# Threshold attention layer: the mask of three of eight column tiles moves from TensorE to VectorE

### What is the reference?

```python
h = input
s1 = h @ a[:C, 0]
s2 = h @ a[C:, 0]
e = s1[:, :, None] + s2[:, None, :]
e = jnp.where(e > 0, e, ALPHA * e)          # ALPHA = 0.2
mask = adj[None, :, :] > THRESHOLD          # adj holds zeros and ones
att = jnp.where(mask, e, NEG_INF)
att = jax.nn.softmax(att, axis=2)
h_prime = jnp.einsum('bij,bjc->bic', att, h)
return jax.nn.elu(h_prime)
```

### What was edited?

Column tiles 0, 1 and 2 no longer get a masked score tile. TensorE writes the bare spread row of s1 once, and ScalarE takes the uplift of the three tiles from it. Tiles 3 to 7 go on as before, the first of them into the other buffer. The six units of the three tiles are exponentials of unmasked scores; VectorE then takes the smaller of each and 1 and multiplies it by the adjacency in place, and TensorE's product waits for that. VectorE's list of work runs over all 16 units: it adds up unit u+2, where that is one of its own, and then cuts off unit u.

```diff
...
-    UNITS = 2 * NT
+    UNITS, PLAIN = 2 * NT, 3
...
         z_ps = (s1_ps, sums)
+        cut = [u for u in range(UNITS) if u % NT < PLAIN]
         F_ps = [s1_ps[:, 512 * c:512 * c + 4 * (F + 1)].rearrange("p (q f) -> p q f", q=4) for c in range(2)]
...
             def scores_of(j):
-                wait(pe, up_done, j - 1)
+                if j == PLAIN + 1:
+                    pe.wait_ge(up_done, PLAIN)
+                if j > PLAIN + 1:
+                    pe.wait_ge(up_done, j - 1)
                 for n, ch in enumerate(HALVES):
                     for t in range(4 * n, 4 * n + 4):
-                        pe.matmul(z_ps[j % 2][:, tile(t)], s1[:, t:t + 1].broadcast_to([128, 128]), k.ident[:, :],
+                        pe.matmul(z_ps[(j - PLAIN + 1) % 2][:, tile(t)], s1[:, t:t + 1].broadcast_to([128, 128]), k.ident[:, :],
                                   is_transpose=True, start=(t == 4 * n), stop=False, skip_group_check=True)
-                    last = pe.matmul(z_ps[j % 2][:, ch], ident_half[:, :], k.maskT[:, j, ch], start=False, stop=True, skip_group_check=True)
+                    last = pe.matmul(z_ps[(j - PLAIN + 1) % 2][:, ch], ident_half[:, :], k.maskT[:, j, ch], start=False, stop=True, skip_group_check=True)
                 last.then_inc(z_f, 1)
             def spread(c):
...
             pe.wait_ge(s1_done, 1)
             pe.wait_ge(ident_set, 1)
-            for j in range(6):
+            for t in range(NT):
+                last = pe.transpose(s1_ps[:, tile(t)], s1[:, t:t + 1].broadcast_to([128, 128]), k.ident[:, :])
+            last.then_inc(s1_f, 1)
+            for j in range(PLAIN, 6):
                 scores_of(j)
             spread(0)
             for j in range(6, NT):
...
                     pe.matmul(sums_ps, ones[:, :], total[:, 6, :], start=True, stop=True).then_inc(sums_f, 1)
                 j, c = u % NT, u // NT
                 pe.wait_ge(copied, 1)
+                if u in cut:
+                    pe.wait_ge(cut_done, cut.index(u) + 1)
                 pe.wait_ge(e_done, u + 1)
                 if u == NT:
                     pe.wait_ge(means_done, 1)
...
         @block.scalar
         def _(act):
             def uplift(j):
-                act.wait_ge(z_f, j + 1)
-                act.activation(up[:, j, :], z_ps[j % 2][:, :], ACT.Prelu, bias=s2[:, j:j + 1], alpha=SLOPE).then_inc(up_done, 1)
+                if j < PLAIN:
+                    act.wait_ge(s1_f, 1)
+                    act.activation(up[:, j, :], s1_ps[:, :], ACT.Prelu, bias=s2[:, j:j + 1], alpha=SLOPE).then_inc(up_done, 1)
+                    return
+                act.wait_ge(z_f, j - PLAIN + 1)
+                act.activation(up[:, j, :], z_ps[(j - PLAIN + 1) % 2][:, :], ACT.Prelu, bias=s2[:, j:j + 1], alpha=SLOPE).then_inc(up_done, 1)
             def widen(c):
                 act.wait_ge(less_f, c + 1)
...
                 maximum(t)
             below(1)
             dve.tensor_scalar(lone[:, :], nmax[:, :], -0.5 * MASKED, None, ALU.is_ge).then_inc(lone_done, 1)
-            for u in by_vector:
-                if u == by_vector[2]:
+            def cut_off(u):
+
+                dve.wait_ge(e_done, u + 1)
+                dve.scalar_tensor_tensor(out=P[u][:, :], in0=P[u][:, :], scalar=1.0,
+                                         in1=k.adjT[:, u % NT, HALVES[u // NT]].bitcast(F32), op0=ALU.min, op1=ALU.mult).then_inc(cut_done, 1)
+
+            for u in range(UNITS):
+                if u + 2 in by_vector:
+                    add_up(dve, u + 2).then_inc(t_vector, 1)
+                if u == 6:
                     dve.wait_ge(lone_done, 1)
                     dve.wait_ge(sums_f, 1)
                     dve.tensor_tensor(means[:, :, :], sums_ps.unsqueeze(1).broadcast_to([128, NT, F + 1]),
                                       lone[:, :].unsqueeze(2).broadcast_to([128, NT, F + 1]), ALU.mult).then_inc(means_done, 1)
-                add_up(dve, u).then_inc(t_vector, 1)
+                if u in cut:
+                    cut_off(u)
             divide(0)
             finish(0)
             norm.centre(dve, 0)
```

More of the change, by code:

```diff
@@ L1224, in threshold @@
         z_ps = (s1_ps, sums)
+        cut = [u for u in range(UNITS) if u % NT < PLAIN]
         F_ps = [s1_ps[:, 512 * c:512 * c + 4 * (F + 1)].rearrange("p (q f) -> p q f", q=4) for c in range(2)]
-        (ones_set, copied, folded, ident_set, s2_product, s2_done, s1_product, s1_done, s2_f, z_f, maxed, z_done, top_done, less_done, less_f,
-         less_wide, up_done, t_pool, t_vector, e_done, av_done, lone_done, sums_f, means_done, att_done, f_turned, f_done,
+        (ones_set, copied, folded, ident_set, s2_product, s2_done, s1_product, s1_done, s2_f, s1_f, z_f, maxed, z_done, top_done, less_done, less_f,
+         less_wide, up_done, t_pool, t_vector, e_done, cut_done, av_done, lone_done, sums_f, means_done, att_done, f_turned, f_done,
          r_done, o_done, low_done, elow_done, join_done, x_done) = (sem(n) for n in (
-            "ones_set", "copied", "folded", "ident_set", "s2_product", "s2_done", "s1_product", "s1_done", "s2_f", "z_f", "maxed", "z_done", "top_done",
-            "less_done", "less_f", "less_wide", "up_done", "t_pool", "t_vector", "e_done", "av_done", "lone_done",
+            "ones_set", "copied", "folded", "ident_set", "s2_product", "s2_done", "s1_product", "s1_done", "s2_f", "s1_f", "z_f", "maxed", "z_done", "top_done",
+            "less_done", "less_f", "less_wide", "up_done", "t_pool", "t_vector", "e_done", "cut_done", "av_done", "lone_done",
             "sums_f", "means_done", "att_done", "f_turned", "f_done", "r_done", "o_done", "low_done", "elow_done", "join_done", "x_done"))
```

### Where does the old version spend its time?

How to read it: one execution, slowest core, us unless ns; L and a number is a source line. 1 busy time by engine, 2 the same in 40 slices (tenths; PEclk the granted TensorE clock), 3 DMA queues, 4 the chain that set the end, 5 groups by cost and what they waited for, 6 DMA issues and landing times. The chain is left out here.

```text
span 524.8 us, 5949 instructions; the slowest of 8 cores (517.3 to 524.8 us)
## 1 busy us (share of the span) xinstructions
PE 431.4 (82%) x1913; PEld 282.8 (54%) x1913; DVE 389.6 (74%) x608; ACT 349.3 (67%) x536; POOL 236.0 (45%) x181
## 2 busy tenths in 40 slices
PE   3127699999996399999999999999997794984992
PEld 3124433333333267777777777777872573731660
DVE  4136778988999669898989898989972886935213
ACT  3037798888833268888888888888862782482321
POOL 8000648888820600555555555555671501291001
PEclk9999889999999589999999999999998997898797
DMA  6980620000000001101222100121211000000000
GB/s 123 206 241 1 121 41 1 0 1 0 0 2 0 1 0 22 20 22 21 21 21 20 22 21 21 20 22 22 21 21 20 0 2 1 1 0 0 1 0 21
DMA packets 17393, 14.45 MB, mean 28 GB/s; under 512 B 11858, under 2 KB 13010, under 8 KB 17362
## 3 DMA queue, kind: packets, MB, share of 16 engines
q1 hardware_dynamic: 15058, 7.78, 9.6%
q0 software_dynamic: 2304, 6.29, 5.0%
HBM read 15.87 MB, written 0.30 MB: 31 GB/s over the span
## 5 line engine op out<-in xcount | busy, mean ns | idle before, releaser
L986 DVE TENSOR_TENSOR heads_PTl<-heads_T_ps,heads_PTh 128x512 fp32r<-128x512 f32 x128 | 84.6, 686 | 9.8 <-ACT heads_PTh L886 9.4
L886 ACT ACTIVATE heads_PTh<-heads_T_ps 128x512 fp32r<-128x512 f32 x128 | 74.3, 595 | 21.9 <-PE heads_T_ps L811 19.9
L981 DVE CUSTOM_DVE_ANT_0 heads_neg<-heads_S_ps,program_mask 128x1024 f32<-128x1024 f32 x64 | 77.8, 1217 | 11.3 <-PE heads_S_ps L799 10.6
L605 POOL TENSOR_TENSOR messages_y<-messages_y,messages_e 128x1024 f32<-128x1024 f32 x22 | 56.8, 2594 | 59.5 <-ACT messages_e L571 58.9
L895 ACT ACTIVATE heads_P<-heads_neg,heads_nmax 128x1024 f32<-128x1024 f32 x64 | 73.9, 1155 | 9.8 <-DVE heads_nmax L981 9.6
L811 PE MATMUL heads_T_ps<-program_ident,heads_P 128*128 128x128 f32 x512 | 76.5, 272 | 0.0
L799 PE MATMUL heads_S_ps<-heads_x_cols,heads_y_st 128*128 128x512 f32 x256 | 72.6, 409 | 4.4 <-DVE heads_y_st L945 2.0
L811 PEld LDWEIGHTS heads_T_ps<-program_ident,heads_P 128*128 128x128 f32 x512 | 63.5, 140 | 17.6 <-DVE heads_PTl L986 0.5
L822 PE MATMUL heads_O_ps<-heads_PTh,heads_x_rows 128*128 128x512 f32 x128 | 61.6, 481 | 4.1 <-DVE heads_att L952 2.5
L799 PEld LDWEIGHTS heads_S_ps<-heads_x_cols,heads_y_st 128*128 128x128 f32 x256 | 48.6, 194 | 20.3 <-DVE heads_y_st L945 5.0
L501 PE MATMUL messages_g_ps<-messages_part,program_two 128*64 128x512 f32 x120 | 57.7, 604 | 0.1
(11 more groups left out here) (336 smaller groups left out, 825.5 us busy)
## 6 DMA issues: line engine op xcount, KB each, us to landing
program_adjT<-in_adjT_dram POOLq DMA_DIRECT2D x8, 512.0 KB, 21.4
heads_rB<-row_dram SPq DMA_DIRECT2D x16, 256.0 KB, 5.7
program_mask<-in_adj_dram POOLq DMA_DIRECT2D x8, 256.0 KB, 12.8
messages_rdeg_b<-deg_dram SPq DMA_DIRECT2D x1, 512.0 KB, 6.3
program_wT<-in_WhT_dram SPq DMA_DIRECT2D x2, 256.0 KB
program_w_twice<-in_L_gnn_Wh_dram SPq DMA_DIRECT2D x2, 256.0 KB
program_x<-in_x_dram SPq DMA_DIRECT2D x1, 256.0 KB, 4.3
hyper_xT<-in_xT_dram SPq DMA_DIRECT2D x1, 256.0 KB, 6.3
```

The costliest lines, as they stand in the source:

```text
L605: pool.tensor_tensor(ys, ys, es, ALU.add).then_inc(t_pool, 1)
L886: act.activation(PTh[n % 4][:, :], t_bank(t_item(n // 8, n % 8))[:, :], ACT.Copy).then_inc(pt_hi, 1)
L981: dve.tensor_tensor_reduce(neg[i % 2][:, :], S_ps[r % 2][:, :], k.mask[:, i, :], -1.0, 3.0e38, ALU.add, ALU.min, nmax[:, i % 2, :]).then_i ...
L986: dve.tensor_tensor(PTl[n % 4][:, :], t_bank(t_item(n // 8, n % 8))[:, :], PTh[n % 4][:, :].bitcast(F32), ALU.subtract).then_inc(pt_lo, 1)
```

### How long did it take before?

| | before |
|---|---|
| median of 3 runs (lowest to highest) | 525.87 us (524.24 to 526.58) |
| the profiled execution's own time | 526.5 us |
| its span on the slowest core | 524.8 us |
| spans of the eight cores | 517.3 to 524.8 us |
| mean granted TensorE clock, slowest core | 0.949 |
| busy: PE, DVE, ACT, POOL | 82%, 74%, 67%, 45% |

### Did it help?

Change in run time: +0.58%.

The kernel with the change takes 528.87 us (median of 5 runs, 527.87 to 529.50) beside 525.85 us of before: the ratio is 1.0058, with a 95% interval of 1.0037 to 1.0079. It is about 3 us slower, where 0.2 us faster was forecast, and lies outside the range given. The profiled execution has a span of 527.2 us on its slowest core, which is core 4 (core 3 in the profile of before), so times since the layer's start are compared, not times in the span. The layer's start is VectorE's first pass in it: 445.87 us on core 3 of before, 445.72 us on core 4 of after.

The account below looks back on a forecast made before the run. Two chains bound the layer: score tiles between TensorE and ScalarE, then TensorE's product; only the first shortens. 1.2 us gained less a 0.75 us cut gives -0.5 us, 525.4 us, raised for the clock to 525.6 us, range 524.0 to 527.3 us.

Parts of the forecast that it names:

- the forecast's two outcomes: Whole kernel: 525.4 us if TensorE's clock holds, 527.2 us if it falls ahead of the product, four chances in ten.
- TensorE's product bounds the layer and keeps its length: From 463.10 us on TensorE alone is the limit, busy 14.76 of 14.80 us; the product's end releases everything behind it.
- removed mask matmuls shorten only the chain of scores and uplifts: The removed matmuls lie only in the TensorE-ScalarE chain, 451.51 to 462.42 us; the product keeps every matmul.
- The last uplift ends 1.2 us earlier: End of the score chain: bare row ready 0.7 us earlier, three uplifts without waits about 0.5 us; 461.2 instead of 462.4 us.
- A cut costs 0.75 us with its handover, as a like pass takes 0.69 us: VectorE's 128x512 SBUF pass behind the first exponential adds 0.75 us, so the product begins 0.5 us earlier.
- The other five cuts fit, since VectorE is busy for only 5.09 of 14.80 us: During the product, the remaining 3.4 us of VectorE cuts fit into VectorE's free time.
- The rival: the longer idle time lets the clock fall, 1.8 us, four chances in ten: TensorE idles 2.6 us before the product; clock falls: +1.8 - 0.5 = +1.3 us, 527.2 us; four chances in ten.

### Why was the prediction wrong?

The forecast was 525.6 us, a gain of 0.2 us within 524.0 to 527.3 us; the kernel took 528.87 us, 3.0 us more than before. Weighted with its own chances, the forecast's two outcomes give 0.6 x 525.4 + 0.4 x 527.2 = 526.1 us and not 525.6 us; that would have been 2.8 us too low as well.

The main cause: the six new masking passes on VectorE (minimum with 1, times the adjacency, over 128x512, both operands in SBUF) can't run beside GpSimd's additions. They took 1.75 us (median) instead of the 0.69 us forecast, and GpSimd's additions, which the change lets start 1.2 us earlier after the layer's start, held up three tiny VectorE passes ahead of the first of them as well, 3.0 us instead of 0.5 us. TensorE's product, which sets the end of the layer, so started 18.7 us after the layer's start instead of 17.2 us. The idle time of TensorE ahead of it grew from 1.8 to 4.5 us, its clock fell, and the product took 16.5 us instead of 14.8 us. With TensorE kept busy ahead of it and the clock at 1.00 throughout, the product still took 15.8 us, so 1.0 us of that growth is waits for cuts and the other 0.7 us goes with the clock. Numbers that show it: with the exponentials handed over in PSUM and GpSimd's additions held back until the tiny passes were over, the time was 525.41 us beside 525.31 us of before (ratio 1.0008, 0.9986 to 1.0031), and with TensorE also kept busy ahead of the product 524.88 us.

The steps, one by one:

- *TensorE's product bounds the layer and keeps its length; removed mask matmuls shorten only the chain of scores and uplifts.* Right for the removed matmuls: without the cuts the product took 14.8 us as before. With the cuts it did not keep its length.
- *The last uplift ends 1.2 us earlier.* Right: 1.2 us as a median over the cores, and with the cuts left out the product started 1.2 us earlier than before and the kernel took 523.90 us, ratio 0.9971.
- *A cut costs 0.75 us with its handover, as a like pass takes 0.69 us.* This is the step that failed. The 0.69 us were right for the pass alone: the last of the six, which ran when GpSimd's additions were over, took 0.68 us, and so did all six with one operand in PSUM; beside the additions the median was 1.75 us. The handover was a little too low too: with the exponentials in PSUM and GpSimd held back, the product began 1.6 to 1.7 us after the last uplift, instead of 0.7 us before the change, so an undisturbed cut adds 0.9 to 1.0 us to that path, GpSimd's later start included. The pass that the 0.69 us were taken from (VectorE's product for the scores, at the layer's start) seems to hold a GpSimd pass up rather than wait for one, and this sign in the trace of before was passed over. Timeline of GpSimd there:

```profile
447.42 1.05 POOL L1252 TENSOR_TENSOR threshold_total<-threshold_values 128x260 f32<-128x260 f32 x1
448.55 0.41 POOL L1254 TENSOR_TENSOR threshold_total<-threshold_total 128x130 f32<-128x130 f32 x1
449.04 0.30 POOL L1256 TENSOR_TENSOR threshold_total<-threshold_total 128x65 f32<-128x65 f32 x1
```

  From 65 to 130 elements the addition grows by 0.11 us, so 260 should take about 0.63 us, or 0.70 us on the line from 130 elements to the 1.27 us of 512; it took 1.05 us. The 0.35 to 0.42 us too many, an estimate, are about what VectorE's score product, both operands in SBUF, still had to run (447.20 to 447.88 us). No run tested this reading. The other sign is in the source: VectorE's own additions took "less" from PSUM and GpSimd's took it from SBUF, and VectorE's ran at 0.68 us beside GpSimd's all the time.
- *The other five cuts fit, since VectorE is busy for only 5.09 of 14.80 us.* Wrong for the same reason: an engine's free time is no use to a pass that must wait for another engine. With 26 transposes more on TensorE, which held the clock at 1.00, and the cuts as they were, TensorE still waited 0.7 us inside the product. With GpSimd's additions held back until the tiny passes were over, and the cuts as they were, the product took 17.5 us on all cores, on the one that kept a clock of 1.00 as well.
- *What an earlier GpSimd start does* was not a step of the forecast at all. It put the additions in front of the three tiny passes; with the additions held back these took 0.17 us each again, and the product began 1.2 us earlier than with the change alone.
- *The rival: the longer idle time lets the clock fall, 1.8 us, four chances in ten.* The mechanism was right and its size nearly so. With the exponentials in PSUM and GpSimd held back, TensorE idled 2.8 us, the clock fell on four cores of eight, and the product took 1.6 us longer on these (16.4 to 16.5 us beside 14.8 us). In the kernel with the change the idle time became 4.5 us and not 2.6 us, and the clock fell on all eight cores. That it falls some 1.9 us into an idle stretch, as in the 8.4 us one it was read from, did not carry over: here it fell only in the last part of the 4.5 us (a mean of 0.97 over them on the slowest core).

The Trainium skill, "SBUF — State Buffer", section "Who interferes with whom", says that a VectorE instruction with two SBUF inputs contends with a GpSimd instruction that reads SBUF, since its second input comes through a shared read interface, and that one with at most one SBUF input, outside the two-port modes, doesn't. By that rule the cut waits and the cut from PSUM doesn't, and the runs agree, 1.75 us beside 0.68 us. The same section calls the shared port pair an exclusive lock and says that the order of issue decides who blocks; the tiny passes, which ended 1.2 us apart as the additions do, agree.

### What carries over to other kernels?

Before a pass goes to VectorE, see what GpSimd does in that stretch: if both of the pass's operands are in SBUF, cost it at its own time plus up to one instruction of GpSimd, here 0.7 + 1.0 us, or hand one operand over in PSUM, where it stays at 0.7 us. When a change lets an engine start earlier, list the small passes of its neighbour that used to run ahead of it. And an idle time ahead of TensorE's bounding stretch has two prices, its own length and the clock, up to 1.6 us here and nothing where late passes set the length anyway; look at both before trading TensorE work for a handover.

### What did the runs show of the hardware that was not expected?

- A tiny pass pays the whole wait: 128x4 elements took 1.19 us instead of 0.16 us behind a GpSimd addition. The pass with one SBUF input and constants (a tensor_scalar over 128x4) took 1.19 us as well, while the next one of this kind (a tensor_scalar over 128x8) took 0.16 us right behind it; why the first was long is left open. The Trainium skill, "SBUF — State Buffer", section "Who interferes with whom", counts tensor_scalar among the operations that can enter a two-port mode; that this one did is not shown here.
- It costs both sides: beside the cuts the longest of GpSimd's additions took 1.73 us, against 1.28 us when the cuts read PSUM.
- The clock's fall is not fixed by the length of the idle time. After 2.8 us of it, with the cuts reading PSUM and GpSimd held back, the clock fell on four cores and stayed on four. It also fell twice at a shorter one, 1.9 us, which the change opens between the score tiles: on one core with TensorE kept busy ahead of the product, and on core 3 with the cuts reading PSUM, where the next stretches were granted 0.55 and 0.50; on the other cores of these two runs it stayed. Windows of core 3:

```profile
446.50:448.00 1.50, 1.50 (x12) 1.08 (x10) 1.50 (x3) 1.23 (x2) 0.00 (x0) 0.95 0.00 0
448.00:449.95 1.95, 0.06 (x2) 0.01 (x1) 1.92 (x5) 1.95 (x3) 0.00 (x0) 1.00 0.00 0
449.95:451.00 1.05, 1.05 (x5) 0.99 (x6) 0.98 (x4) 0.95 (x1) 0.00 (x0) 0.55 0.00 0
451.00:453.50 2.50, 2.50 (x11) 1.99 (x11) 2.50 (x5) 0.77 (x1) 0.00 (x0) 0.50 0.00 0
```

  Its last uplift ended 17.1 us after the layer's start and not at 15.2 to 15.4 us as on the others.
